# Two front banks that alternate in the first cross-attention layer

### Which function is being tuned?

```python
q = layernorm(x) @ Wq            # 128 tokens x 512
k, v = ctx @ Wk, ctx @ Wv        # 128 tokens x 512 each
attn = softmax(q @ k.T / 8)      # for each head and batch
x = x + (attn @ v) @ Wo + bo
```

### What was edited?

The job that makes the keys gets number 1 and the one that makes the queries number 2, on every engine. Both stay where they are in each engine's order, so the jobs are now done in the order 0, 1, 2, 3: banks 0, 1, 0, 1. In SyncE's loop the two jobs that read cT are now 1 and 3.

```diff
@@ ORDER["l0x"]
-        PE=[("S", 0, "own"), ("F", 0, "next"), ("OP", 0, "before"), ("F", 2, "next"), ("T", 0, "last"), ("F", 1, "next"),
+        PE=[("S", 0, "own"), ("F", 0, "next"), ("OP", 0, "before"), ("F", 1, "next"), ("T", 0, "last"), ("F", 2, "next"),
             ("T", 1, "last"), ("F", 3, "next"), ("V", 0, "last")],
-        ACT=[("F", 0, "next"), ("E", 0, "own"), ("F", 2, "next"), ("E", 1, "own"), ("F", 1, "next"), ("O", 0, "last"),
+        ACT=[("F", 0, "next"), ("E", 0, "own"), ("F", 1, "next"), ("E", 1, "own"), ("F", 2, "next"), ("O", 0, "last"),
              ("F", 3, "next")],
@@ SyncE
-                for job in (2, 3):
+                for job in (1, 3):
                     r, k = place(front_at["l0x"], 4, b // 2 - 1, b % 2, job)
@@ ScalarE
-                        act.activation((qT if u == 1 else kT)[t][:, 0:BANK], bk[:, :], ACT.Copy,
-                                       scale=64 ** -0.5 if u == 1 else 1.0).then_inc(f_drained[r], 1)
+                        act.activation((kT if u == 1 else qT)[t][:, 0:BANK], bk[:, :], ACT.Copy,
+                                       scale=64 ** -0.5 if u == 2 else 1.0).then_inc(f_drained[r], 1)
@@ TensorE
                         if u == 1:
-                            drained(i, s, 0)
-                            last = product(0, W0X[:, 0, :], 0, 4, yT[t])
-                        if u == 2:
                             if isinstance(i, int) and 2 * i + s == 0:
                                 pe_.wait_ge(in_w0x, 16)
                             pe_.wait_ge(cT_ready[t], 16 * (s // 2 + 1) + 16 * i)
                             last = product(0, W0X[:, 1, :], 0, 4, cT[t])
+                        if u == 2:
+                            drained(i, s, 0)
+                            last = product(0, W0X[:, 0, :], 0, 4, yT[t])
```

### Where does the old version spend its time?

One profiled execution on the slowest core, in us unless ns is written; L12 is line 12 of the kernel. 1 busy time (PEld: TensorE's weight loads), 2 busy tenths in 40 slices (PEclk: granted clock), 3 DMA queues, 4 the chain that ended last, 5 costly groups with the idle time before them and its releaser, 6 DMA issues.

```text
span 1307.3 us, 29244 instructions
## 1 busy us (share of the span) xinstructions
PE 1162.1 (89%) x10050; PEld 892.5 (68%) x10050; DVE 991.3 (76%) x2228; ACT 871.7 (67%) x2398; POOL 560.6 (43%) x669
## 2 busy tenths in 40 slices
PE   7889889999988999997888899988999989997835
PEld 4677677788865788885666677766788666666413
DVE  6776677766767899998777777777666787887687
ACT  4666366665664799996888777864666447775573
POOL 5710366676652222246222331133777417882100
PEclk8999999999999999998999999998999899998877
DMA  5230000000001566660000010004222028750001
GB/s 164 67 94 16 20 2 2 2 2 2 2 2 47 198 207 217 214 206 30 2 2 3 2 44 3 2 2 127 88 85 78 1 55 207 187 145 2 1 0 33
DMA packets 38865, 83.71 MB, mean 64 GB/s; under 512 B 6066, under 2 KB 19762, under 8 KB 38740
## 3 DMA queue, kind: packets, MB, share of 16 engines
q1 hardware_dynamic: 38740, 82.07, 20.3%
HBM read 80.40 MB, written 1.64 MB: 63 GB/s over the span
## 4 chain that ended last, share of the span: by engine, by line
PE 59%; DVE 20%; ACT 12%; issue 6%; POOL 2%; DMA 1%; SPq 0%; POOLq 0%; DVEq 0%; ACTq 0%
PE score_bank L1656 18%; ACT h_all L1100 8%; PE f_bank L1690 6%; PE score_bank L1515 6%; DVE top_score L2000 4%; PE f_bank L1418 4%; PE turn_bank L1531 4%; PE turn_bank L1690 3%; PE out_bank L1690 3%; DVE work L2012 3%; PE out_bank L1571 2%; DVE part_max L2398 1%; PE f_bank L1450 1%; PE f_bank L1443 1%; DVE st L1948 1%
## 5 line engine op out<-in xcount | busy, mean ns | idle before, releaser
L1100 ACT ACTIVATE h_all<-score_bank,top_score 128x128 f32<-128x128 f32 x896 | 279.7, 401 | 101.4 <-DVE top_score L2000 100.4
L1656 PE MATMUL score_bank<-parts 128*128 128x512 f32 x1040 | 296.9, 403 | 9.6 <-DVE h_parts L2206 6.4
L1656 PEld LDWEIGHTS score_bank<-parts 128*128 128x128 f32 x1040 | 191.7, 190 | 75.2 <-DVE h_parts L2206 18.3
L2000 DVE TENSOR_REDUCE top_score<-score_bank 128x4 f32<-128x512 f32 x224 | 143.1, 681 | 103.8 <-PE score_bank L1515 103.8
L2206 DVE TENSOR_TENSOR h_parts<-score_bank,h_parts 128x512 fp32r<-128x512 f32 x260 | 178.2, 686 | 2.2 <-ACT h_parts L1215 2.1
L1215 ACT ACTIVATE h_parts<-score_bank 128x512 fp32r<-128x512 f32 x260 | 155.8, 599 | 31.8 <-PE f_bank L1690 8.8
L783 POOL TENSOR_TENSOR small<-small,half_neg 128x4 f32<-128x4 f32 (+4 forms) x24 | 36.7, 1530 | 173.0 <-DVE small L1975 82.4
L2178 DVE TENSOR_TENSOR score_bank<-work,score_bank 128x512 f32<-128x512 f32 x124 | 86.3, 696 | 8.9 <-ACT score_bank L1192 4.2
L1192 ACT ACTIVATE score_bank<-score_bank,wset 128x512 f32<-128x512 f32 x128 | 84.7, 662 | 11.4 <-PE score_bank L1656 6.1
L808 POOL TENSOR_TENSOR h_all<-h_all,prob_rec 128x512 f32<-128x512 f32 x64 | 66.2, 1043 | 60.8 <-DVE prob_rec L2004 60.6
L1531 PE MATMUL turn_bank<-CF,h_all 128*128 128x128 f32 x512 | 81.7, 283 | 11.7 <-DVE work L2012 7.1
(11 more groups left out here) (413 smaller groups left out, 2609.1 us busy)
## 6 DMA issues: line engine op xcount, KB each, us to landing
work<-gates_l0m SPq DMA_DIRECT2D x62, 512.0 KB, 3.8
W0X<-gates_l2m SPq DMA_DIRECT2D x32, 256.0 KB, 3.9
CTX<-gates_l2m SPq DMA_DIRECT2D x32, 256.0 KB, 3.8
wset<-in_l0m SPq DMA_DIRECT2D x32, 128.5 KB, 3.6
W0X<-gates_l1m SPq DMA_DIRECT2D x8, 512.0 KB, 3.9
wset<-in_l1m SPq DMA_DIRECT2D x8, 384.0 KB, 4.5
CTX<-gates_l1m SPq DMA_DIRECT2D x6, 512.0 KB, 3.9
big<-in_w0f SPq DMA_DIRECT2D x4, 512.0 KB, 4.0
```

The costliest lines, as they stand in the source:

```text
L1100: last = act.activation(held[c][:, P * m:P * m + P], score_bank[c][:, P * m:P * m + P], ACT.Exp, bias=top_score[c][:, m:m + 1], **sums)
L1656: last = pe_.matmul(bk[:, :], wt, y[:, x], start=(part == 0), stop=(part == len(parts_of) - 1))
L2000: dve.tensor_reduce(top_score[c][:, :], split(score_bank[c][:, :], HEADS), AX_X, ALU.max, negate=True)\
```

### What were the times without the change?

| | |
|---|---|
| median of 3 runs | 1308.9 us (1308.16 to 1309.29) |
| profiled execution | 1309.09 us, its span 1307.3 us |
| TensorE matmul (PE) | 1162.1 us busy, 89% of the span |
| TensorE weight load (PEld) | 892.5 us, 68% |
| VectorE (DVE) | 991.3 us, 76% |
| ScalarE (ACT) | 871.7 us, 67% |
| GpSimd (POOL) | 560.6 us, 43% |
| mean granted TensorE clock | 0.965 of full |

### What was predicted before the run?

TensorE was taken as busiest but idle 0.75 us a step, V waiting for ScalarE's copy. Early lead 6.5 plus 7.2 in eight steps made 13.7 us; 1309.09 - 13.7 - 0.2, plus 0.2 for the join, gave 1295.4 (range 1293.0 to 1300.3).

### Did it help?

Change in run time: -1.1%.

| | before | changed kernel |
|---|---|---|
| median | 1309.1 us (1308.16 to 1312.44, 4 runs) | 1295.9 us (1293.15 to 1296.63, 4 runs) |
| profiled execution, span | 1309.09, 1307.3 us | 1296.63, 1294.8 us |
| mean granted clock | 0.965 | 0.963 |

The ratio is 0.9885 (95% interval 0.9858 to 0.9912): 13.2 us less by the medians, where 13.5 were forecast (1308.9 to 1295.4). Two later measurements of the same kernel gave 0.9896 (0.9874 to 0.9917) and 0.9898 (0.9866 to 0.9929).

The account below looks back on a forecast made before the run.

Parts of the forecast that it names:

- V's start in a steady step: Steady step: V needs K's copy, not Q's, and starts at about 88.87, 0.91 us earlier, behind the second turn.
- The step: Each of the eight steady steps from 77.15 falls from 7.97 to 7.06 us; 7.2 us together (6.0 to 7.3).
- The cover of the copy of Q: Steady step: the wait for Q's copy moves behind V and weighing, which cover it by 1.2 us.
- The first two batches: Start of the layer: no gain counted; VectorE is held by transfers, the last landing at 11.5, then by its normalisation.
- Batches 2 and 3: Batch at 23.46 and the plain step after it: 0.9 us each (first 0.2 to 0.9), lead 1.8 us.
- The batch with the table loads: Batch at 42.44: V starts 1.85 us earlier, full clock expected, 3.4 us won; some 1.6 less if the clock falls.
- Three steps under GpSimd's products: Steps up to 77.15: lead goes from 5.2 to 6.5 us, L948 holding up the first normalisation; bounds 2.7 and 7.9.
- The join: F0 at 143.21: SyncE's last bias transfers may come late, loss 0 to 1.1 us; 0.2 us left for it.
- rival (b): Part is given back: late bias transfers (up to 1.1 us) or another half-clock stretch (1.6 us); 1296.5 to 1298.5; 13%.
- (a): VectorE and GpSimd set the early pace: lead at 77.15 is 2.7 us, time 1299.0 us; 20%.
- (d): Nothing won: the scores wait for both copies anyway and swallow V's early start; 1308.9 us; 3%.
- (c): Clock falls in the alternating stage: 5.8 us more per half-clock step, 1324 us with five such steps; 2%.

Follow-up runs that it names:

- Experiment 1: Changed kernel with one wait put back, V waiting for the copy of Q: ratio 1.0021 to the kernel before, median 1312.6 us.
- experiment 6: Idle ScalarE copies ahead of Q's copy: changed kernel with two 0.9925, with four 1.0008; kernel before with two 1.0201 (all ratios to the kernel before).
- experiment 5: Kernel before with GpSimd's nine weight products cut into quarters: ratio 1.0001 to the kernel before.
- experiment 2: Changed kernel with V waiting for Q's copy again only in the fronts of batches 8 to 15: ratio 0.9967 to the kernel before, median 1305.5 us.
- Experiments 6 and 7: The second of these: kernel before with two idle ScalarE copies, plus six idle TensorE products in V's wait: ratio 1.0094 to the kernel before, 1324.6 us.

### Why was the prediction right, step by step?

- **V's start in a steady step.** The forecast gives 0.44 us behind the turn as its basis, and 88.87, which is 0.46 behind it (88.41 + 0.44 would be 88.85); measured 89.51 - 89.05 = 0.46. Experiment 1 shows that this wait is the gain.
- **The step.** Forecast 7.06, measured 6.96. Off by the distance from V to the weighing, 1.06 forecast and 0.96 measured (V's own row is 1.02 us long where it was 1.13; the reason stays open). The eight steps gave 63.79 - 55.97 = 7.8 us in place of 7.2: this term lies outside its own range, whose upper bound was 7.3. VectorE's copy is next, as forecast, with 0.07 us of slack in place of 0.17.
- **The cover of the copy of Q.** Forecast 1.2 us, measured 1.11; experiment 6 confirms it from both sides.
- **The first two batches.** Nothing was won. In this trace batch 1's maximum even came 1.1 us later, behind a transfer that landed at 12.3 and not at 11.5, and the normalisation held up by GpSimd's sum took 4.42 us and not 3.73. The landing differs by chance: VectorE waited for it until 11.1 to 12.7 us in the traces of all the kernels here.
- **Batches 2 and 3.** Forecast 0.9 + 0.9. From the table: (32.52 - 23.23) - (32.34 - 24.33) = 1.3, and 7.98 - 6.90 = 1.1. The first has the clock's luck in it: 0.8 and 0.7 in the other two traces, and nothing against the kernel of experiment 5, which differs from the kernel before only in GpSimd's later products and takes 8.03 there, not 9.29. So no gain is shown for that step.
- **The batch with the table loads.** Forecast 3.4, measured 12.02 - 8.59 = 3.4. Its parts came as forecast too: V's pause is 1.33 us (forecast 1.3) and the clock full.

```profile
44.48 1.13 PE L1444 MATMUL f_bank<-W0X,cT 128*128 128x512 f32 x2 [1.33 <-ACT work L1147]
```

  But the reason that I gave for the clock, the shorter idle stretch, isn't shown. Experiment 1 has the long wait again, 3.31 us, takes 10.50 there, and its clock stayed full from 30 to 60 us; in the kernel before and in that of experiment 5, with 2.09 us, it fell (12.02 and 12.04). So 1.9 us are the wait's, and 1.5 are the clock's, with a cause that stays open.
- **Three steps under GpSimd's products.** Forecast 1.3, measured 24.63 - 23.73 = 0.9. The third L948 came only 0.85 us earlier (65.74), and not the 1.8 that I had taken: the lead at batch 3, when GpSimd was released, was 1.3 us, and one of its products took 3.27 us in place of 2.85. The hold-up of the first normalisation was as forecast (it began 0.45 us behind the start of L948 and ended just after it). I had left out the cast at 68.89, which came where GpSimd had been waiting before, and held up the second normalisation.
- **The sum at the end of the layer.** Forecast 13.7, measured 140.94 - 127.53 = 13.4; the terms' errors, +0.6 for batches 2 and 3, +0.6 for the eight steps, -0.4 for the three under GpSimd, and the late start of 1.1, add up to -0.3. Three of them are at least twice as large as their sum: that the total came so close is in part luck. That V's wait made the gain is not.
- **The join.** F0 of the next layer moved from 143.21 to 129.80, so by the same 13.4, and waits 0.81 us for y_tok as before. SyncE's last bias transfer was issued at 126.51; nothing waited for it. The 0.2 us left for it weren't needed. (So rival (b) didn't come either; its upper bound of 1298.5 should read 1295.4 + 1.1 + 1.6 = 1298.1.)
- **Behind it** 12.5 of the 13.4 us are left in the span, which the sum had passed on whole. The next layers' share of half clock differs from execution to execution: the traced one of experiment 2 took 1312.8 against a median of 1305.5.
- **The signs.** V waited for no copy from 45 us on, no half clock stood around 48, y_tok wasn't held at the third L948, and the last batch's first maximum came at 127.53, all as forecast. The scores did wait for L1147 once, 0.8 us, in an early batch; the forecast said never.
- **The rivals.** (a) didn't come: the lead at 77.15 was 5.6, not 2.7 (and not the 6.5 of the forecast). (d) is refuted by experiment 6. (c) didn't come: the clock is 1.00 over the stage, whose pauses the change takes away. But experiment 6 shows that it can come in this very stage. Its price was too high: I had 5.8 us for a step, and a hit step lost 1.6, for the clock fell for V, the weighing and the scores and not for the whole step. The Trainium skill (TensorE: Matmul & The Clock Gate, A second HAM failure mode: psum-queue depth-cycling) puts such a fall down to TensorE's pauses between groups of products. Experiments 6 and 7 agree with that in so far as the clock fell with a pause of 1.77 us a step and stayed full with 0.49. Alternating banks are not needed for it here: the clock fell in the kernel in which they don't alternate.

### What carries over to other kernels?

Where results go through two banks in turn, look at which job stood before each one in the order in which they are done, and not at the numbers: a renumbering that costs no instruction let a product start earlier, and the steady steps became 1.0 us shorter. A wait that can't be avoided (here the scores' for the copy of Q) was free as long as other ready work of TensorE stood in front of it; lengthen it on purpose, once within and once beyond the cover, to know how much there is. When an engine's idle time goes, read the other engines' hold-ups again: one that cost little before (here VectorE behind GpSimd, 0.7 us) can cost more afterwards (2.8).

### What did the runs show of the hardware that was not expected?

A pause of TensorE of 0.75 or 0.83 us a step left its clock at 2.4 GHz, and so did one of 1.0 us in front of the scores (experiment 6, four copies). With one of 1.77 us a step it fell to 1.2 GHz (weighing 1.97 in place of 1.09 us) in half of the steps, and each of those took 1.6 us longer. Six idle products in that pause, leaving 0.49 us of it idle, brought the full clock back, 13.4 us in the layer and 12.6 in the medians. A pause of 3.31 us that came once left it full, one of 2.09 us that came once did not; why stays open. And VectorE's normalisation, 0.69 us by itself, was held up by three kinds of GpSimd instruction: it took 4.42 us beside the sum of two tensors (4.51 us), 1.97 behind a cast (1.89), and 1.57 beside a product with a column of scalars (2.84):

```profile
45.99 2.84 POOL L943 TENSOR_SCALAR big<-big,GCOL 128x1024 f32<-128x1024 f32 x1
...
46.07 1.57 DVE L2009 TENSOR_TENSOR h_all<-h_all,prob_rec 128x512 f32<-128x512 f32 x1
```

Beside the first two it ended 0.5 to 0.6 us behind GpSimd's instruction; beside the product it ended 1.2 us before it.
